# Attention maxima in two bfloat16 parts, four heads per transpose, and statistics by the aggregating instruction

**Trace summary.** How to read it: one execution, slowest core, us unless ns; L and a number is a source line. 1 busy time by engine, 2 the same in 40 slices (tenths; PEclk the granted TensorE clock), 3 DMA queues, 4 the chain that set the end, 5 groups by cost and what they waited for, 6 DMA issues and landing times. The chain is left out here.

```text
span 1440.5 us, 28514 instructions
## 1 busy us (share of the span) xinstructions
PE 1249.8 (87%) x7970; PEld 811.8 (56%) x7971; DVE 955.2 (66%) x3291; ACT 696.0 (48%) x1359; POOL 875.8 (61%) x992
## 2 busy tenths in 40 slices
PE   4999988699998658999999999779999989988872
PEld 2556555577766434554555555345656567766651
DVE  5887875355444468999999998366867543346664
ACT  1111110366555439888888888511111146555551
POOL 1465656444787547787777752136666647777773
PEclk9999989799999979999999999879999999999996
DMA  9993223689999713333232310033233268899997
GB/s 366 395 399 133 86 102 115 206 290 297 290 307 292 221 17 44 45 42 44 39 47 40 43 23 1 1 147 120 85 122 108 95 222 278 264 291 352 378 366 247
DMA packets 123974, 250.55 MB, mean 174 GB/s; under 512 B 23168, under 2 KB 72960, under 8 KB 122496
## 3 DMA queue, kind: packets, MB, share of 16 engines
q0 software_dynamic: 55296, 127.71, 30.0%
q1 hardware_dynamic: 61088, 104.89, 21.5%
q10 hardware_dynamic: 7520, 17.14, 3.5%
HBM read 134.58 MB, written 115.08 MB: 173 GB/s over the span
## 5 line engine op out<-in xcount | busy, mean ns | idle before, releaser
L255 POOL DMA_INDIRECT sorted_x<-r_xn,rows x256 | 261.4, 1021 | 192.2 <-DVE rows L355 103.8
L844 POOL DMA_INDIRECT results<-e_y,e_dest x192 | 188.0, 979 | 76.3 <-issue 45.9
L882 PE MATMUL e_p_u<-up,e_xT 128*128 x1536 | 208.3, 279 | 6.7 <-ACT e_hT L938 6.0
L882 PEld LDWEIGHTS e_p_u<-up,e_xT 128*128 128x128 f32 x1536 | 189.2, 194 | 12.6 <-issue 11.9
L1345 POOL DMA_INDIRECT x_res<-results,rows x104 | 165.7, 1593 | 25.7 <-issue 24.8
L1381 DVE TENSOR_REDUCE a_mx<-a_p_s 128x2 f32<-128x512 f32 x256 | 170.1, 683 | 13.8 <-PE a_p_s L1629 13.6
L945 ACT ACTIVATE e_y<-e_p_y 128x512 f32<-128x512 f32 x192 | 114.5, 597 | 127.8 <-DMA results<-e_y,e_dest 68.1
L874 PE MATMUL e_p_x<-ident,e_xt 128*128 128x128 f32 x768 | 127.9, 290 | 48.7 <-DMA e_xt<-sorted_x 45.2
L530 ACT ACTIVATE r_hT<-r_p_g 128x512 f32<-128x512 f32 x64 | 38.2, 597 | 264.8 <-PE r_p_u L576 264.8
L1530 ACT ACTIVATE a_prob<-a_p_e 128x512 f32<-128x512 f32 x256 | 147.5, 605 | 20.1 <-PE a_p_e L1640 18.8
L874 PEld LDWEIGHTS e_p_x<-ident,e_xt 128*128 128x128 f32 x768 | 82.6, 143 | 114.9 <-DMA e_xt<-sorted_x 66.3
(11 more groups left out here) (210 smaller groups left out, 2302.6 us busy)
## 6 DMA issues: line engine op xcount, KB each, us to landing
sorted_x<-r_scratch SPq DMA_DIRECT2D x48, 528.0 KB, 16.3
e_xt<-sorted_x POOLq DMA_DIRECT2D x96, 264.0 KB, 4.6
e_xt<-sorted_x SPq DMA_DIRECT2D x96, 264.0 KB
e_dn<-in_dn SPq DMA_DIRECT2D x384, 64.0 KB, 3.4
results<-e_y POOLq DMA_DIRECT2D x96, 256.0 KB, 3.7
yk<-results ACTq DMA_DIRECT2D x28, 512.0 KB
up<-in_up SPq DMA_DIRECT2D x2, 4096.0 KB, 21.1
up<-in_up SPq DMA_DIRECT2D x8, 1024.0 KB, 5.3
```

The lines of the kernel that those rows point to most:

```text
L255: pool.indirect_dma_start(io.sorted_x[:, :], bass.IndirectOffsetOnAxis(ap=st.rows[:, k, t:t + 1], axis=0), xn[:, t, :], None).then_inc(sca ...
L844: pool.indirect_dma_start(io.results[:, :], bass.IndirectOffsetOnAxis(ap=dest[:, i:i + 1], axis=0), y[p % 4][:, j, :], None).then_inc(y_ou ...
L882: last = nc.tensor.matmul(p_u[b][:, j * P:(j + 1) * P], xT[b][:, j, c, :], st.up[:, ds(at[j] + c * 2 * F, 2 * F)], start=(c == 0), stop=(c ...
```

**Old kernel.**

- median of three runs: 1446.67 us (1445.32 to 1447.23)
- profiled execution, its own time: 1442.32 us
- its span: 1440.5 us
- busy over the span: TensorE, VectorE, ScalarE, GpSimd: 87%, 66%, 48%, 61%
- maximum reductions (L1381), first and last start: 525.2 and 909.2 us
- maxima transposes (L1651): 512, 16 for each half batch

**Task.**

```python
x = x + 0.5 * ffn(layernorm(x))          # 64 experts, top 4, and 2 shared ones
x = x + attention(layernorm(x))          # 16 heads of 16, 8 key heads, rotary
x = x + 0.5 * ffn(layernorm(x))

scores = einsum('bhsd,bhtd->bhst', q, k_e) / sqrt(16)
out = einsum('bhst,bhtd->bhsd', softmax(scores), v_e) @ wo
```

**Patch.** The maxima are kept in two bfloat16 parts, not three, laid out so that the parts of the four key heads of one half batch stand side by side. One transpose then carries four heads: it writes 8 rows, where one head wrote 3. ScalarE copies these 8 rows to each of the four heads, and rows of -1 on the key side select a head's own two. The mean and the variance are formed by `bn_aggr` on VectorE, for the layer itself and for the one behind; GpSimd adds epsilon and takes the power. A wait for `bn_stats` is placed one reduction earlier.

```diff
-    MP = 3
+    MP = 2
...
-        mrest = m.sb(n + "mrest", [P, TB, NH // 2])
-        mparts = [m.sb(n + f"mparts{i}", [P, TB, NH // 2, MP], BF16) for i in range(2)]
+        mparts = [m.sb(n + f"mparts{i}", [P, TB, REP, HK, MP], BF16) for i in range(2)]
...
             def root(b):
                 if there(b):
+                    pool.wait_ge(norm_link, 2 * b + 2)
+                    pool.tensor_tensor(out=var_eps[:, :], in0=moments[:, :, 1], in1=out_eps[:, 0:TB], op=ALU.add).then_inc(var_ready, 1)
                     pool.wait_ge(var_ready, b + 1)
                     pool.tensor_tensor(out=rstd[:, :], in0=var_eps[:, :], in1=power[:, :], op=ALU.pow).then_inc(rstd_ready, 1)
             def out_root(f):
-
                 if there(f):
-                    links = 4 * (f - 1)
-                    to_mean = st.mean[:, ds(TB * (f - 1), 2 * TB)]
-                    pool.wait_ge(out_stats_done, TB * (f + 1))
-                    pool.tensor_tensor(out=out_apart[:, :], in0=out_st[:, :, 1], in1=out_st[:, :, 4], op=ALU.subtract)
-                    pool.tensor_tensor(out=out_var[:, :], in0=out_st[:, :, 2], in1=out_st[:, :, 5], op=ALU.add)
-                    pool.tensor_tensor(out=to_mean, in0=out_st[:, :, 1], in1=out_st[:, :, 4], op=ALU.add).then_inc(out_link, 2)
-                    pool.wait_ge(out_link, links + 2)
-                    pool.tensor_tensor(out=out_var[:, :], in0=out_var[:, :], in1=out_share[:, :], op=ALU.mult)
-                    pool.tensor_tensor(out=out_apart[:, :], in0=out_apart[:, :], in1=out_half[:, :], op=ALU.mult)
-                    pool.tensor_tensor(out=to_mean, in0=to_mean, in1=out_half[:, :], op=ALU.mult).then_inc(out_link, 2)
-                    pool.wait_ge(out_link, links + 4)
-                    pool.tensor_tensor(out=out_var[:, :], in0=out_var[:, :], in1=out_eps[:, :], op=ALU.add)
-                    pool.tensor_tensor(out=out_apart[:, :], in0=out_apart[:, :], in1=out_apart[:, :], op=ALU.mult).then_inc(out_link, 2)
-                    pool.wait_ge(out_link, links + 6)
-                    pool.tensor_tensor(out=out_var[:, :], in0=out_var[:, :], in1=out_apart[:, :], op=ALU.add).then_inc(out_link, 2)
-                    pool.wait_ge(out_link, links + 8)
+                    pool.wait_ge(out_stats_done, 2 * TB * (f + 1))
+                    pool.tensor_tensor(out=st.mean[:, ds(TB * (f - 1), 2 * TB)], in0=out_moments[:, :, 0], in1=one[:, 0:2 * TB],
+                                       op=ALU.mult).then_inc(out_link, 1)
+                    pool.tensor_tensor(out=out_var[:, :], in0=out_moments[:, :, 1], in1=out_eps[:, :], op=ALU.add).then_inc(out_link, 1)
+                    pool.wait_ge(out_link, f + 1)
                     pool.tensor_tensor(out=st.rstd[:, ds(TB * (f - 1), 2 * TB)], in0=out_var[:, :], in1=out_power[:, :], op=ALU.pow)\
                         .then_inc(out_rstd_ready, 2)
...
                 nc.vector.memset(parts[i][:, :, :, :], 0.0).then_inc(cleared, 1)
             v.wait_ge(cleared, 4)
             for i in range(2):
-                nc.vector.memset(parts[i][:, NH:NQK, MS, 0:MP], -1.0).then_inc(cleared, 1)
+                for u in range(HK):
+                    nc.vector.memset(parts[i][:, NH + u:NQK:HK, MS, u * MP:(u + 1) * MP], -1.0).then_inc(cleared, 1)
                 nc.vector.memset(val[i][:, :, :, HD:HD + 1], 1.0).then_inc(cleared, 1)
             def maximum(b, k):
...
                 if there(b):
                     v.wait_ge(max_done, UNITS * b + HU * (hf + 1))
-                    heads = mx[:, :, hf * NH // 2:(hf + 1) * NH // 2]
-                    part = [mparts[hf][:, :, :, i] for i in range(MP)]
-                    links = 6 * b + 3 * hf
-                    nc.vector.tensor_copy(part[0], heads).then_inc(mlink, 1)
-                    v.wait_ge(mlink, links + 1)
-                    nc.vector.tensor_tensor(mrest[:, :, :], heads, part[0], ALU.subtract).then_inc(mlink, 1)
-                    v.wait_ge(mlink, links + 2)
-                    nc.vector.tensor_copy(part[1], mrest[:, :, :]).then_inc(mlink, 1)
-                    v.wait_ge(mlink, links + 3)
-                    nc.vector.tensor_tensor(part[2], mrest[:, :, :], part[1], ALU.subtract).then_inc(m_ready, 1)
+                    heads = mx[:, :, hf * NH // 2:(hf + 1) * NH // 2].rearrange("p q (u r) -> p q r u", r=REP)
+                    nc.vector.tensor_copy(mparts[hf][:, :, :, :, 0], heads).then_inc(mlink, 1)
+                    v.wait_ge(mlink, 2 * b + hf + 1)
+                    nc.vector.tensor_tensor(mparts[hf][:, :, :, :, 1], heads, mparts[hf][:, :, :, :, 0], ALU.subtract).then_inc(m_ready, 1)
             def divide(f, q):
...
                         t = TB * b + j
                         nc.vector.bn_stats(stats[:, j, :], X[:, ds(t * D, D)]).then_inc(stats_done, 1)
+            def wait_stats(b):
+                if there(b):
+                    v.wait_ge(stats_done, TB * b + TB)
+
             def spread(b):
                 if there(b):
-                    v.wait_ge(stats_done, TB * b + TB)
-                    variance(v, nc, stats[:, :, :], mean[:, :], apart[:, :], var_eps[:, :], norm_link, 3 * b, var_ready)
+                    for j in range(TB):
+                        nc.vector.bn_aggr(moments[:, j, :], stats[:, j, :]).then_inc(norm_link, 1)
             def out_stats(f, par):
...
                     for j in range(TB):
                         nc.vector.bn_stats(out_st[:, TB * par + j, :], X[:, ds((TB * f + j) * D, D)]).then_inc(out_stats_done, 1)
+            def wait_out_stats(f):
+                if there(f):
+                    v.wait_ge(out_stats_done, 2 * TB * f + TB)
+
+            def out_spread(f, par):
+
+                if there(f):
+                    for j in range(TB):
+                        nc.vector.bn_aggr(out_moments[:, TB * par + j, :], out_st[:, TB * par + j, :]).then_inc(out_stats_done, 1)
+
             def normalise(b):
                 if there(b):
                     v.wait_ge(rstd_ready, b + 1)
-                    v.wait_ge(norm_link, 3 * b + 3)
+                    v.wait_ge(norm_link, 2 * b + 2)
                     wait(v, xT_done, b)
                     for j in range(TB):
                         t = TB * b + j
-                        nc.vector.tensor_scalar(xn[:, j, :], X[:, ds(t * D, D)], mean[:, j:j + 1], rstd[:, j:j + 1],
+                        nc.vector.tensor_scalar(xn[:, j, :], X[:, ds(t * D, D)], moments[:, j, 0:1], rstd[:, j:j + 1],
                                                 ALU.subtract, ALU.mult).then_inc(xn_ready, 1)
             def turn(p, j):
...
                 for k in range(UNITS):
                     if k == 9:
                         summed(s + 2, par)
+                    elif k == 11:
+                        wait_stats(s + 2)
+                    elif k == 14:
+                        wait_out_stats(s - 2)
                     elif k == 12 and there(s - 2):
                         v.wait_ge(x_added, s - 1)
                         if not par:
...
                     elif k == 13:
                         normalise(s + 2)
                     elif k == 14:
+                        out_spread(s - 2, par)
                         keep_qkT(s + 1, 1 - par, 3)
                     elif k == 15:
                         split_max(s, 1)
...
         def _(act):
             for dst, src in loads:
                 act.dma_start(dst, src).then_inc(weights_in, 16)
-            act.wait_ge(cleared, 8)
+            act.wait_ge(cleared, 6 + 2 * HK)
             def exponential(b, k):
                 if there(b):
...
                 if there(b):
                     act.wait_ge(mT_done, 2 * b + hf + 1)
-                    rows = slice(MROW[r], MROW[r] + MP)
+                    rows = slice(MROW[r], MROW[r] + HK * MP)
                     nc.scalar.activation(qkT[par][rows, hf * NH // 2 + r:(hf + 1) * NH // 2:REP, :],
-                                         p_mT[rows, :].rearrange("p (u t) -> p u t", u=HK), ACT.Copy).then_inc(mT_copied, 1)
+                                         p_mT[rows, 0:S].unsqueeze(1).broadcast_to([HK * MP, HK, S]), ACT.Copy).then_inc(mT_copied, 1)
             def keep_o(b, hf):
                 if there(b):
...
                 if there(b):
                     pe.wait_ge(m_ready, 2 * b + hf + 1)
                     wait(pe, o_copied, 2 * b - 1 + hf)
-                    for u in range(HK):
-                        for q in range(TB):
-                            for r in range(REP):
-                                last = nc.tensor.transpose(p_mT[MROW[r]:MROW[r] + MP, (u * TB + q) * P:(u * TB + q + 1) * P],
-                                                           mparts[hf][:, q, REP * u + r, :], ident_b[:, :])
+                    for q in range(TB):
+                        for r in range(REP):
+                            last = nc.tensor.transpose(p_mT[MROW[r]:MROW[r] + HK * MP, q * P:(q + 1) * P],
```

(14 more changed lines are left out.)

**After the run.** Change in run time: -0.87%.

| | before | after |
|---|---|---|
| median of four runs | 1446.35 us (1445.32 to 1447.23) | 1434.11 us (1432.81 to 1436.06) |
| profiled execution: own time, span | 1442.32, 1440.5 us | 1432.81, 1431.0 us |
| first to last start of a maximum reduction | 525.2 to 909.2: 384.0 us | 527.4 to 901.5: 374.1 us |
| last such start to the end of the span | 531.3 us | 529.5 us |

The ratio is 0.9913, with a 95% interval of 0.9891 to 0.9935: faster by 12.2 us. Between the two profiled executions the span differs by 9.5 us; the attention pipeline alone is 9.9 us shorter.

What follows compares the result with a forecast made beforehand. The prediction took VectorE as the bound, TensorE close behind: about 1.6 us of VectorE work saved a batch, not all returned, so 1.0 us times 16 batches, 16 us (8 to 22), giving 1431 us, range 1422 to 1441.

Steps and rivals of the forecast that it cites:

- VectorE leads, with TensorE close behind: Attention layer, steady stretch: VectorE sets the pace, busy 46.1 of 50 us, TensorE 46.8; TensorE's score loads wait for maximum reductions.
- The size of a stage: Attention layer: a batch takes 24.0 us, from 400 maxima transposes in 300 us at 32 a batch.
- VectorE's saving: Maxima split and statistics on VectorE: 1.33 us from split operations and 0.3 us from statistics, about 1.6 us a batch.
- The small statistics operations: VectorE's statistics: seven operations, 1.12 us, become two aggregations, plus two from GpSimd, at 0.2 us each; 0.3 us saved.
- TensorE's 24 transposes fewer: Maxima transposes on TensorE: 24 of 32 small ones go, at 38 ns each, 0.92 us a batch.
- The shorter wait for the split: TensorE's wait for the split maxima, about 0.97 us a batch, gets shorter; no size given for the saving.
- GpSimd's extra operation holding up the normalisation: Between variance and power on GpSimd: one more operation can delay the normalisation by some 0.3 us a batch.
- The strongest way to the other side: Aggregations cost 0.6 us each, VectorE waits 0.4 us a batch for GpSimd; kernel near 1453 us; slower given 0.05.
- The removal of most of GpSimd's output statistics is off the path: GpSimd's statistics for the layer behind: removing most lies off the path, as GpSimd has a fifth of its time free.
- 1.0 us a batch: Attention layer: net time returned by the whole change for each of 16 batches, range 0.5 to 1.4 us.

**Why the prediction was right in direction and range, and where it was not.**

The change made the kernel 12.2 us faster (1446.35 to 1434.11 us); forecast were 16 us, with a range of 8 to 22 that held it. The main cause: VectorE's split of the first half's maxima into bfloat16 parts and TensorE's transposes of these parts were on the way to ScalarE's work. TensorE stood 11.6 us in 300 us for the split before and 0.7 us after; ScalarE's row then ran without a pause, and GpSimd, which had stood 0.68 us a stage for ScalarE's second parts (8.2 us in 12 stages), no longer did. From ScalarE's copy of the first outputs to the transposes that need GpSimd's third parts of the second tile (the stretch) a stage took 7.92 us before and 7.25 after, which is 0.67 of the 0.70 us that a stage lost. The direction was right for a reason that the prediction named; that the total fell into the range owes something to chance, as it was taken from the saved work of an engine that did not set the pace.

- "VectorE leads, with TensorE close behind": this step failed. VectorE and TensorE had the largest busy shares, but with the aggregating statistics alone VectorE lost 0.58 us of work a stage and the stage 0.10 us. A chain through four engines set the pace: VectorE's split, TensorE's transposes, ScalarE's row, GpSimd's third parts. The Trainium skill ("Perfetto Trace Analysis", Identifying the Most-Contended Engine) says to optimise the engine of highest occupancy first; here ScalarE, third with 42.8 us of 50, and GpSimd, last with 39.1, held the two rows that bounded the stretch, so these runs do not bear that out. The Trainium skill's remark ("Perfetto Trace Analysis", Optimization Strategies), that when TensorE idles one looks for the engines that block it, fits the 0.86 us that TensorE stood for the split in one stage before.
- The size of a stage: 24.0 us was had by counting 400 transposes in 300 us, whose edges cut groups of 16. From start to start it is 24.7 us.
- VectorE's saving, forecast as 1.6 us a stage: its busy time by stage went from 22.74 to 21.46 us, 1.28 us. The split operations fell by 1.14 us (2.51 to 1.37) and not by 1.33, as the two that remain grew longer in the mean (cast 0.305 to 0.349 us, subtraction 0.269 to 0.324). The small statistics operations fell by 0.30 us, as forecast, but by luck: the seven overlap and filled 0.78 us, not 1.12, and the four aggregations, at 0.160 us each and overlapping by pairs, filled 0.48 us, not 0.8. VectorE's cast of query and key parts took 0.23 us a stage more than before (0.73 to 0.96), which nothing in the forecast had.
- TensorE's 24 transposes fewer, at 38 ns each 0.92 us: 0.66 us a stage was measured (1.22 to 0.56). The 38 ns shared out the 0.22 us of each train's last transpose among 16; the starts are 26 ns apart, and a train of four keeps that end. With four heads a transpose alone, three parts kept, a stage fell by 0.31 us; with two parts alone, all 16 transposes kept, by 0.53 us; with both by 0.57 us. The shorter wait for the split, which the prediction named without a price, was worth more than the transposes it priced.
- GpSimd's extra operation holding up the normalisation: the wait came, and larger than the 0.3 us forecast (8.1 us in 13 stages, 0.62 us), but off the path. With GpSimd's addition of epsilon left out, VectorE waited 3.3 us less for the power and 3.7 us more for TensorE's scores, and a stage took 23.94 us against 23.98. The strongest way to the other side rested on this wait and on an aggregation of 0.6 us; the wait cost next to nothing, and an aggregation took 0.160 us.
- "The removal of most of GpSimd's output statistics is off the path": this step failed. GpSimd formed these statistics, the mean and variance for the layer behind, in nine small operations every second stage. Without most of them a stage gained 0.10 us alone and 0.13 us on top of the changed maxima. With the old maxima, the stretch behind these nine operations fell from 8.13 to 7.82 us in four stages when only the statistics were changed, as VectorE's split no longer ran beside GpSimd's delayed third parts (1.76 in place of 2.08 us), and the others stayed at about 7.8. With the changed maxima and the old statistics it ran 7.49 to 7.76 us in the five stages with the nine operations ahead of it and 7.22 or 7.23 us in all but one of the others; the whole change has 7.22 or 7.23 us in nearly all. A fifth of free time in the mean says nothing of a stage in which that engine is full.
- 1.0 us a batch: 0.70 was measured. The forecast took two thirds of one engine's saved work. What bounded the return was the next row of work: GpSimd's two gathers end 5.95 us into the stretch, where ScalarE's second parts end (5.96). With ScalarE's copies of the maxima halved the stretch fell by 0.06 us, with the gathers put behind the third parts by 0.01, with both by 0.68. The second half's split became 0.4 us shorter too, but the rest of a stage hardly moved (16.76 and 16.73 us); what bounds that rest was not tried.

**What to carry to other kernels.**

Where several engines hand work round in a pipeline, cut one stage at its hand-offs and compare stretches start to start, over the same stages in both kernels, since stages with extra work can be longer by 0.3 us. A busy share of 92% did not say that VectorE led, and one of 78% did not say that GpSimd had room at the place that mattered. Two changes that shorten one wait do not add, and two rows that end together give nothing until both are moved: try them alone and together.

**What the hardware showed beyond expectation.**

The same split of 16 columns took VectorE 0.9 us in the second half of a stage and up to 2.1 us in the first. Of the 99 recorded operations of the split from 560 to 860 us, the 34 that overlap GpSimd's third parts took 0.35 to 0.60 us; the other 65 took 0.17 to 0.24 us, also the 43 of them beside a gather. The timeline of the kernel before, in the next stage:

```profile
681.71 0.18 DVE L1391 CAST a_mparts<-a_mx 128x16 bf16<-128x16 f32 x1
681.93 0.60 DVE L1393 TENSOR_TENSOR a_mrest<-a_mx,a_mparts 128x16 f32<-128x16 f32 x1
682.46 1.28 POOL L1296 TENSOR_TENSOR a_parts<-a_rest,a_parts 128x256 bf16<-128x256 f32 x1
682.56 0.60 DVE L1395 CAST a_mparts<-a_mrest 128x16 bf16<-128x16 f32 x1
683.09 1.03 POOL L1298 TENSOR_TENSOR a_parts<-a_rest,a_parts 128x128 bf16<-128x128 f32 x1
683.20 0.59 DVE L1397 TENSOR_TENSOR a_mparts<-a_mrest,a_mparts 128x16 bf16<-128x16 f32 x1
```

Two of four such operations were taken away by the change, so it saved more where GpSimd made its third parts. The Trainium skill ("SBUF — State Buffer", SBUF: two separate sides) says that VectorE and GpSimd share a pair of ports as an exclusive lock, which an operation of VectorE with two inputs in SBUF takes against a reading GpSimd operation, the loser waiting for the whole instruction. The timing of the subtractions agrees with that (the first one, of 16 columns, took up to 0.60 us against a median of 0.176); it was not tested by itself, and which operation waited for which can't be read from these records. The casts, with one input, are held up as long, and no run here shows why.
